# Second-quantile counting steps over seven of a segment's eight maxima, with the first tiles of the output stage prepared in their gaps and by halves

### Which function is being tuned?

```python
def _quant_act_int8(x):
    amax = jnp.maximum(jnp.quantile(jnp.abs(x), 1.0 - 0.005), 1e-5)
    s = 127 / amax
    q = jnp.clip(jnp.round(x * s), -128, 127) / s
    ...
def _quant_w_ternary(w):
    gamma = jnp.mean(jnp.abs(w)) + 1e-5
    q = jnp.clip(jnp.round(w / gamma), -1.0, 1.0) * gamma
    ...
# h: layer norm of x (4096 tokens x 512)
h = _qlinear(h, w1)                       # 4096 x 2048, first quantile
h = jax.nn.gelu(h, approximate=False)
out = _qlinear(h, w2)                     # second quantile, over all 4096 x 2048 values of gelu(h)
x = x + out
```

### Which lines change?

The six steps count only the first seven of each segment's eight values (1792 instead of 2048 columns per engine). The count of the eighth values is split between VectorE and ScalarE, and the scales are worked out before the flag; after a full search they are worked out again. ScalarE loads the Gelu table ahead of the steps, and takes one 512-wide piece of the Gelu of tiles 0 and 1 behind each step's count, the last two pieces behind the Gelu of the quantile. Tile 0 is made into integers, transposed and copied in two halves, and the transposes of tile 1 stand between the two halves of tile 0's product. The order of ScalarE in the first octet becomes: two half copies, Gelu 2, copy 1, Gelu 3, Gelu 4, copy 2, and so on. Semaphore counts rise by one for the extra half.

```diff
...
 Z_SMP = GUESSES + 1
 Z_STEP0 = 2 + 3 * GUESSES
 Z_SAMPLE = CAND2 // 8
+Z_TOP7 = CAND2 // 2 * 7 // 8
 BIG_NEG = -1.0e30
 WSCALE = 64.0
...
         z_sample = cand2[0][:, 0:Z_SAMPLE]
         junk_z = mid_t[:, 1536:1536 + Z_SAMPLE // 2].bitcast(bf16)
+        z_top7 = [at.rearrange("p (s e) -> p s e", e=8)[:, :, 0:7] for at in cand2]
+        z_eighth = [at.rearrange("p (s e) -> p s e", e=8)[:, :, 7] for at in cand2]
         c_zneg, c_zstep, c_zsg, c_zrank, c_zseg = [col(n) for n in range(53, 58)]
         junk2 = piece_t[:, 0:CAND2 // 2].bitcast(bf16)
...
                 load_z(u)
             for u in range(TILES):
                 if OCT <= u < TILES - 4:
-                    sp.wait_ge(S["dve_q2"], u + 1)
+                    sp.wait_ge(S["dve_q2"], u + 2)
                     load_z(u + 4)
                 if u + 4 < TILES:
                     if u >= 4:
...
             for j in range(4, 7):
                 act.wait_ge(st_z[j], 16 * KEPT0)
+            def gelu(v, signal=True):
+                ins = nc.scalar.activation(v, v, ACT.Gelu, scale=c_gelu)
+                if signal:
+                    ins.then_inc(S["act_g2"], 1)
+            def gelu_piece(n):
+                gelu(xs_t[:, GW * n:GW * (n + 1)], signal=n % (HID // GW) == HID // GW - 1)
+            nc.scalar.preload_act_table_set("gelu_and_others")
             for i in range(Z_STEPS):
                 act.wait_ge(S["sel2_thr"], i + 1)
-                nc.scalar.activation(junk2[:, CAND2 // 2:CAND2], cand2[1], ACT.Sign, scale=-1.0,
+                nc.scalar.activation(junk2[:, CAND2 // 2:CAND2 // 2 + Z_TOP7], z_top7[1], ACT.Sign, scale=-1.0,
                                      bias=c_cand, accum_out=cnt_a).then_inc(S["sel2_acnt"], 1)
+                gelu_piece(i)
             act.wait_ge(S["sel2_thr"], Z_STEPS + 1)
+            nc.scalar.activation(junk2[:, CAND2 // 2:CAND2 // 2 + CAND2 // 16], z_eighth[1], ACT.Sign, scale=-1.0,
+                                 bias=c_zt, accum_out=cnt_a).then_inc(S["sel2_acnt"], 1)
             nc.scalar.activation(c_t, c_zt, ACT.Gelu, scale=c_gelu).then_inc(S["sel2_acnt"], 1)
+            for n in range(Z_STEPS, 2 * HID // GW):
+                gelu_piece(n)
             act.wait_ge(S["dve_flag2"], 1)
...
             nc.end_all_ifs()
-            def gelu(v):
-                nc.scalar.activation(v, v, ACT.Gelu, scale=c_gelu).then_inc(S["act_g2"], 1)
-
             def gelu_kept(u):
                 gelu(xs_t[:, HID * u:HID * (u + 1)])
...
             def evacuate_q2T(o, k):
-                act.wait_ge(S["pe_q2"], OCT * o + k + 1)
+                act.wait_ge(S["pe_q2"], OCT * o + k + 2)
                 if k >= 2 or not is_first(o):
                     act.wait_ge(S["pe_y"], OCT * o + k - 1)
                 nc.scalar.copy(q2T[:, k % 2, :, :], q2T_bank(k % 2)).then_inc(S["act_q2"], 1)
-            gelu_kept(0)
-            gelu_kept(1)
-            for k in range(OCT):
+            def evacuate_q2T_half(half):
+                js = slice(half * JT // 2, (half + 1) * JT // 2)
+                act.wait_ge(S["pe_q2"], half + 1)
+                nc.scalar.copy(q2T[:, 0, js, :], q2T_bank(0)[:, js, :]).then_inc(S["act_q2"], 1)
+            for half in range(2):
+                evacuate_q2T_half(half)
+            gelu_kept(2)
+            evacuate_q2T(0, 1)
+            gelu_kept(3)
+            for k in range(2, OCT):
                 if k + 2 < OCT:
                     gelu_kept(k + 2)
                 else:
...
             dve.wait_ge(S["sel2_thr"], 1)
             for i in range(Z_STEPS):
                 step = float(Z_HALF >> i)
-                ts(junk2[:, 0:CAND2 // 2], cand2[0], c_cand, None, ALU.is_ge, ALU.add,
+                ts(junk2[:, 0:Z_TOP7].rearrange("p (s e) -> p s e", e=7), z_top7[0], c_cand, None, ALU.is_ge, ALU.add,
                    accum_out=cnt_d).then_inc(S["sel2_cnt"], 1)
                 ch.link(ts(c_keep, c_zt, step / 2, None, ALU.add))
                 dve.wait_ge(S["sel2_tot"], i + 1)
-                ch.link(ts(c_a, bank[7][:, 0:1], float(RANK2 - P * CAND2 // 4), step, ALU.is_ge, ALU.mult))
+                ch.link(ts(c_a, bank[7][:, 0:1], float(RANK2 - P * Z_TOP7 // 2), step, ALU.is_ge, ALU.mult))
                 if i + 1 < Z_STEPS:
                     tt(c_cand, c_a, c_keep, ALU.add).then_inc(S["sel2_thr"], 1)
                     ch.link(tt(c_zt, c_a, c_zt, ALU.add))
...
                 else:
                     ch.link(stt(c_zt, c_zt, 0.5, c_a, ALU.add, ALU.add))
             dve.sem_inc(S["sel2_thr"], 1)
+            ts(junk2[:, 0:CAND2 // 16], z_eighth[0], c_zt, None, ALU.is_ge, ALU.add, accum_out=cnt_d)\
+                .then_inc(S["sel2_cnt"], 1)
             ch.link(tt(c_f, c_zt, c_lo, ALU.subtract))
             ch.link(ts(c_cond, c_f, 1.0, None, ALU.is_lt))
-            ch.link(ts(c_f, c_f, 2.0 * Z_HALF - 1, c_cond, ALU.is_gt, ALU.max))
-            for half in range(2):
-                eighth = cand2[half].rearrange("p (s e) -> p s e", e=8)[:, :, 7]
-                last = ts(junk2[:, half * CAND2 // 16:(half + 1) * CAND2 // 16], eighth, c_zt, None, ALU.is_ge,
-                          ALU.add, accum_out=cnt16[:, half:half + 1])
-            last.then_inc(S["sel2_cnt"], 1)
+            ch.mark(ts(c_f, c_f, 2.0 * Z_HALF - 1, c_cond, ALU.is_gt, ALU.max))
+            dve.wait_ge(S["sel2_acnt"], Z_STEPS + 2)
+            ch.link(ts(c_a, c_t, QUANT_EPS, None, ALU.max))
+            ch.mark(ts(c_b, c_t, GELU_DIP, c_f, ALU.is_le, ALU.max))
+            ch.mark(stt(c_outs, c_a, 1.0 / QMAX, c_gam2, ALU.mult, ALU.mult))
+            ch.link(nc.vector.reciprocal(c_rec, c_a))
+            ch.link(ts(c_s2, c_rec, QMAX, None, ALU.mult))
             dve.wait_ge(S["sel2_tot"], Z_STEPS + 1)
-            ch.link(ts(c_a, bank[7][:, 0:1], 0.5, None, ALU.is_gt))
-            dve.wait_ge(S["sel2_acnt"], Z_STEPS + 1)
-            ch.link(ts(c_b, c_t, GELU_DIP, None, ALU.is_le))
-            ch.link(tt(c_a, c_a, c_f, ALU.max))
-            ch.link(tt(flag_i[:, 1:2], c_a, c_b, ALU.max))
+            ch.link(ts(flag_i[:, 1:2], bank[7][:, 0:1], 0.5 - P * CAND2 // 32, c_b, ALU.is_gt, ALU.max))
             dve.sem_inc(S["dve_flag2"], 1)
             full = dve.value_load(flag_i[0:1, 1:2], min_val=0, max_val=1)
             with dve.If(full > 0):
...
                     dve.wait_ge(S["full2_tot"], i + 1)
                     fs.link(ts(c_km, bank[7][:, 0:1], float(RANK2), c_cand, ALU.is_ge, ALU.mult))
                     fs.link(tt(c_t, c_t, c_km, ALU.max))
+                fs = Chain(dve, S["full2_step"], 3 * BITS + 1)
+                fs.link(ts(c_a, c_t, QUANT_EPS, None, ALU.max))
+                fs.link(nc.vector.reciprocal(c_rec, c_a))
+                fs.mark(ts(c_s2, c_rec, QMAX, None, ALU.mult))
+                fs.link(stt(c_outs, c_a, 1.0 / QMAX, c_gam2, ALU.mult, ALU.mult))
             nc.end_all_ifs()
-            ch.link(ts(c_a, c_t, QUANT_EPS, None, ALU.max))
-            ch.link(nc.vector.reciprocal(c_b, c_a))
-            ch.link(ts(c_s2, c_b, QMAX, None, ALU.mult))
-            ch.link(stt(c_outs, c_a, 1.0 / QMAX, c_gam2, ALU.mult, ALU.mult))
             dve.sem_inc(S["dve_s2"], 1)
...
                 u = OCT * o + k
                 dve.wait_ge(S["act_g2"], u + 1)
-                fs = Chain(dve, S["q1_step"], GROUPS + 1 + 2 * u)
+                fs = Chain(dve, S["q1_step"], GROUPS + 3 + 2 * u)
                 fs.link(ts(v, v, c_s2, ROUND, ALU.mult, ALU.add))
                 q = q2[:, k % 2, :]
                 if k >= 2 or not is_first(o):
-                    dve.wait_ge(S["pe_q2"], u - 1)
+                    dve.wait_ge(S["pe_q2"], u)
+                fs.link(ts(q, v, ROUND + QMAX, ROUND, ALU.min, ALU.subtract))
+                ts(q, q, QMIN, None, ALU.max).then_inc(S["dve_q2"], 1)
+            def integers_half(half):
+                dve.wait_ge(S["act_g2"], 1)
+                v, q = [at[:, half * HID // 2:(half + 1) * HID // 2] for at in (xs_t, q2[:, 0, :])]
+                fs = Chain(dve, S["q1_step"], GROUPS + 1 + 2 * half)
+                fs.link(ts(v, v, c_s2, ROUND, ALU.mult, ALU.add))
                 fs.link(ts(q, v, ROUND + QMAX, ROUND, ALU.min, ALU.subtract))
                 ts(q, q, QMIN, None, ALU.max).then_inc(S["dve_q2"], 1)
...
                 dve.wait_ge(x1_back[k], 16 * o + 16)
                 stt(x1g[:, k, :], bank[4 + k % 4], c_outs, x1g[:, k, :], ALU.mult, ALU.add).then_inc(S["dve_out"], 1)
-            for k in range(OCT):
+            for half in range(2):
+                integers_half(half)
+            for k in range(1, OCT):
                 integers(0, k, xs_t[:, HID * k:HID * (k + 1)])
                 if k >= 2:
                     tile_out(0, k - 2)
...
                 mm(bank[7][:, 0:1], nhalf_h, cnt_a, start=False, stop=True).then_inc(S["sel2_tot"], 1)
             pe.wait_ge(S["sel2_cnt"], Z_STEPS + 1)
             mm(bank[7][:, 0:1], ones_h, cnt_d, start=True, stop=False)
```

(25 more changed lines are left out.)

### What does the profiler show before the change?

How to read it: one execution, slowest core, us unless ns; L and a number is a source line. 1 busy time by engine, 2 the same in 40 slices (tenths; PEclk the granted TensorE clock), 3 DMA queues, 4 the chain that set the end, 5 groups by cost and what they waited for, 6 DMA issues and landing times.

```text
span 884.1 us, 14187 instructions
## 1 busy us (share of the span) xinstructions
PE 770.7 (87%) x4539; PEld 369.5 (42%) x4582; DVE 727.3 (82%) x1746; ACT 538.1 (61%) x737; POOL 272.3 (31%) x222
## 2 busy tenths in 40 slices
PE   5689999999999999999999984169999806999998
PEld 4363353353443533534534321035444303555554
DVE  7668868789789887897897669859999986888885
ACT  3876347536544564385354356158898667888883
POOL 0222357185374563671853435000111100000000
PEclk9889999999999999999999998569999956999999
DMA  9996113213241142042212304637676006399992
GB/s 275 360 358 191 41 26 129 60 66 80 53 128 24 42 129 49 17 138 53 86 54 54 121 1 120 124 114 281 278 289 245 1 1 250 108 326 370 363 361 78
DMA packets 89642, 129.19 MB, mean 146 GB/s; under 512 B 41933, under 2 KB 61261, under 8 KB 84481
## 3 DMA queue, kind: packets, MB, share of 16 engines
q1 hardware_dynamic: 84896, 113.61, 39.3%
q10 hardware_dynamic: 4705, 15.07, 4.8%
HBM read 65.39 MB, written 47.45 MB: 128 GB/s over the span
## 4 chain that ended last, share of the span: by engine, by line
PE 63%; DVE 25%; issue 6%; ACT 3%; DMA 1%; DVEq 0%; POOL 0%; ACTq 0%; POOLq 0%
PE quad L1920 13%; DVE mid L1414 10%; PE quad L1578 9%; PE quad L1697 8%; DVE m_max L1118 5%; PE quad L1666 4%; PE quad L1671 3%; PE quad L1663 3%; PE quad L1675 3%; PE quad L1910 3%; PE quad L1651 3%; PE quad L1641 3%; PE quad L1615 2%; PE quad L1587 2%; PE quad L1620 2%
## 5 line engine op out<-in xcount | busy, mean ns | idle before, releaser
L712 ACT ACTIVATE wmix<-quad 128x512 f32<-128x512 f32 x160 | 82.5, 632 | 125.5 <-PE quad L1651 124.9
L1920 PE MATMUL quad<-wmix,piece 128*128 128x512 bf16 x496 | 113.9, 383 | 1.0 <-issue 0.2
L1841 PE MATMUL quad<-wmix,stage 128*128 128x512 bf16 x501 | 112.8, 383 | 2.2 <-issue 1.5
L1118 DVE TENSOR_REDUCE m_max<-quad 128x8 f32<-128x1240 f32 x64 | 89.7, 1447 | 7.9 <-PE quad L1620 7.8
L563 POOL TENSOR_TENSOR stage<-late,stage 128x512 f16<-128x512 f32 x32 | 45.8, 1431 | 153.2 <-DVE stage L1141 153.2
L1578 PE MATMUL quad<-wmix,stage 128*128 128x512 f16 x384 | 88.4, 385 | 3.8 <-POOL stage L563 2.5
L1697 PE MATMUL quad<-stage,wmix 128*128 128x512 f16 x336 | 75.0, 379 | 0.0
L1841 PEld LDWEIGHTS quad<-wmix,stage 128*128 128x128 bf16 (+1 forms) x512 | 49.4, 99 | 60.1 <-issue 4.1
L1920 PEld LDWEIGHTS quad<-wmix,piece 128*128 128x128 bf16 x512 | 49.4, 99 | 54.5 <-issue 2.5
L973 ACT COPY piece<-quad 128x2048 bf16<-128x2048 bf16 x32 | 59.5, 1860 | 16.2 <-PE quad L1910 15.9
L1615 PE MATMUL quad<-mask_b,mats 128*128 128x310 bf16 x256 | 48.1, 313 | 18.0 <-DVE m_max L1118 7.8
(11 more groups left out here) (278 smaller groups left out, 1541.3 us busy)
## 6 DMA issues: line engine op xcount, KB each, us to landing
stage<-z_spill SPq DMA_DIRECT2D x24, 1024.0 KB, 7.8
z_spill<-qst SPq DMA_DIRECT2D x24, 512.0 KB, 3.0
z_spill<-piece SPq DMA_DIRECT2D x18, 512.0 KB, 2.6
xs<-in_w ACTq DMA_DIRECT2D x8, 1024.0 KB, 9.9
piece<-in_w SPq DMA_DIRECT2D x16, 512.0 KB, 5.4
x_spill<-xs SPq DMA_DIRECT2D x8, 1024.0 KB, 3.9
qst<-x_spill SPq DMA_DIRECT2D x32, 256.0 KB, 7.6
out<-qst SPq DMA_DIRECT2D x32, 256.0 KB, 7.4
```

What stands on the lines that cost most here:

```text
L712: nc.scalar.activation(PT[:, c % 2, i, :], bank[i], ACT.Exp, scale=SCALE)\
L1118: nc.vector.tensor_reduce(m_maxv[:, t, :, 2 * cp:2 * cp + 2], src.rearrange("p i (c m) -> p i c m", c=2), AX, ALU.max)\
L1841: last = mm(dst[:, n * GW:(n + 1) * GW], hqT[:, k, bass.ds(P * t, P)], w1T[:, k, j * P:(j + per_bank) * P], start=k == 0, stop=k == CC - 1)
L1920: last = mm(bank[4 + k % 4], q2T[:, k % 2, j, :], w2T[:, j, :], start=j == 0, stop=j == JT - 1)
```

### How fast was the old version?

| | us |
|---|---|
| median of 3 runs | 887.08 (886.46 to 888.33) |
| the profiled execution's own time | 885.93 |
| its span | 884.1 |
| PE busy | 770.7 (87%) |
| DVE busy | 727.3 (82%) |
| ACT busy | 538.1 (61%) |

### What happened to the run time?

Run time went down by 0.68%.

| | before | after |
|---|---|---|
| median, us | 886.41 (884.05 to 888.33, 6 runs) | 880.31 (879.25 to 881.80, 6 runs) |
| the profiled execution's own time | 885.93 | 880.67 |
| its span | 884.1 | 878.8 |

The ratio is 0.9932, with a 95% interval of 0.9919 to 0.9946: 6.1 us by the medians, 5.3 us by the spans of the two profiles.

The account below looks back on a forecast made before the run. Short dependent steps (six counts, flag and branch, filling of the last pipeline) were taken to bound the kernel where the change acts, then TensorE's pace. Terms 1.5 + 4.4 = 5.9 us took 887.08 to 881.2 us, range 879.2 to 884.0.

Parts of the forecast that it names:

- Steps: Six counting steps: a 1792-wide count should take 2.1 us instead of 2.35, saving 1.5 us over the six.
- strongest way to the slower side: Counting steps: strided reads by seven of eight cost each count a third more, 0.8 us a step; slower given 0.03.
- 889 us: Whole kernel, if strided reads cost more and the full DMA stretch takes back the earlier start: about 889 us.
- Check, scales and Gelu: Between last step and first integer operation: split eighth counts, scales meanwhile, Gelu done; that operation starts 2.8 us sooner.
- Halves: First products: product 0 starts 4.7 us after the first integer operation, not 8.6; 4.4 us left with check and scales.
- ScalarE's new order: First octet: ScalarE does Gelu 3 and 4 ahead of copy 2, delaying the third product by about 1 us.
- The pace of TensorE: Output stage: TensorE sets the pace, a tile every 4.35 us, and keeps the 4.4 us left at the third product.
- full DMA stretch: Later stretch, transfers at 363 GB/s, share 1.01: not shortened; in the slower case it takes back the earlier start's gain.

### Why was the prediction right?

The forecast was 881.2 us and the kernel took 880.31 us. The main cause of the gain is the shorter chain of dependent steps up to the first integer operation: 1.62 us in the six counting steps and 2.80 us between the last of them and that operation, 4.4 of the 5.3 us between the two profiles. The other term of the forecast, the halves, was mis-sized, and that the total came so near is in part luck: TensorE's clock rose sooner, for which the forecast had no term. From the third product (tile 2's) on, nothing in the long output stage got faster.

- **Steps, forecast 1.5 us.** The six steps went from 19.16 to 17.54 us, 1.62 us. The count of 1792 columns takes 2.08 us where that of 2048 took 2.35 us, so reading seven of every eight values costs nothing extra. The forecast's strongest way to the slower side was that it does, by a third of each count. (Its 889 us isn't worked out: six steps that each take 0.8 us more, less the 1.5 us saved and with nothing left of the earlier start, give 890.4 us.) The pieces of Gelu fit into ScalarE's pause: with the Gelus of tiles 0 and 1 moved behind the flag the steps still took 17.53 us.
- **Check, scales and Gelu, forecast 2.8 us.** The distance from the last step's operation to the first integer operation went from 6.37 to 3.57 us, 2.80 us. The two halves of this were put back one at a time: with the check and the scales as before the distance is 5.20 us (1.63 us more), with the Gelus behind the flag 5.52 us (1.95 us more). The two overlap, which is why they add up to more than 2.80 us.
- **Halves, forecast 1.6 us net (4.4 less 2.8), and this term was mis-sized.** The third product came 18.02 us behind the first integer operation, 0.80 us sooner than the 18.82 us of the kernel before; so 3.6 us of these two parts were left at the third product (2.80 and 0.80), where the forecast said 4.4 us. Product 0 started 5.11 us behind that operation, not 4.7 us, and so 3.52 us sooner than before (8.63 us). Two things took back 2.72 us of it. Between the first and the second product lay 7.31 us instead of 5.84 us, since tile 1's transposes stood inside product 0: 1.47 us, for which the forecast named no figure. And ScalarE's new order, forecast at about 1 us, cost 1.25 us: the third product started 5.60 us behind the second, 4.35 us before. The wait that ended last there was for tile 3's integers, whose Gelu stood behind copy 1 (of tile 1's transposes out of PSUM), and not for copy 2, which the forecast named; copy 2 was done at 746.1 us, the third product's weights came at 746.65 us. With Gelu 3 put ahead of copy 1 the distance was 4.35 us again, which shows that this order is the cause.
- **The 0.80 us are the clock's, not the halves'.** The granted clock of TensorE is at half its full level (1.2 of 2.4 GHz) behind the steps, in which TensorE does almost nothing. It rose 12.2 us behind the first integer operation in the kernel before and 9.9 us behind it in the kernel after. With tile 0 whole again it rose 10.0 us behind it, and the third product came at 17.72 us: 1.10 us sooner than in the kernel before, all of it in product 0 (its 15 recorded matmuls took 4.07 us against 5.17 us), and 0.30 us sooner than with the halves. So at the same clock the halves as changed cost 0.30 us, the 0.80 us are 1.10 us of clock less that, and the median of the kernel with tile 0 whole is the same (880.46 us). With the halves and Gelu 3 ahead of copy 1 the third product came at 16.75 us, 0.97 us sooner than with tile 0 whole, the clock again at 9.9 us: the halves gain there, in the profile (the median, 880.45 us, doesn't show it). With TensorE kept at work during the steps and the tile in halves the clock was full and the mark came at 16.21 us.
- **What decides when the clock rises is open.** In the kernel after and the four variants without that filling it rose 30.8 to 31.1 us behind the start of the first of the six counts, whether the first integer operation stood 21.1, 22.8 or 23.1 us behind it; in the kernel before 37.7 us. Each kernel has one profile, so it isn't shown whether the change itself brings the earlier rise. The page "TensorE: Matmul & The Clock Gate" of the Trainium skill says, in its section "What's actually happening", that the number of slow matmuls at a start varies from run to run of the same kernel. No run here shows that for one kernel; between two kernels it was about four in product 0 with tile 0 whole and about nine before.
- **The pace of TensorE keeps the gain.** From the third product to the end it took 132.13 us before, 132.15 us after, and 132.12 to 132.20 us in every variant. In the kernel after the transfers stood at 359 to 362 GB/s and a share of 1.01 to 1.02 from 795 to 835 us, and this full DMA stretch gave nothing back. In the code each load waits for a tile's integers, so the loads move with the tiles; no run tests this reason.
- The medians fell by 6.1 us and the profiles by 5.3 us; the interval of the ratio (4.8 to 7.2 us of 886.41) holds both, and the forecast 5.9 us.

### What carries over to other kernels?

Where a chain of small dependent steps stands ahead of a stage that one engine paces, cost the chain link by link and the stage once, and fill the pauses of an engine there with work of the stage (a Gelu in pieces, scales worked out ahead of a flag). A microsecond off the chain need not come through whole: putting back 1.63 and 1.95 us of it moved the third product away from the last step by 0.76 and 1.03 us only, since TensorE's clock rose at nearly the same time behind the first count and more of the late work ran at the full clock. Splitting the first tile pays less than its earlier start: 3.52 us at product 0 became a loss of 0.30 us at the third product, and a gain of 0.97 us once Gelu 3 stood ahead of copy 1, because the order of the engine that serves several tiles is set anew. Look which tile's work now stands behind which copy. Where the differences are below one or two microseconds, compare the distances between marks in the profiles, and only between profiles whose clock rises at the same distance, before the medians are believed.

### What did the runs show of the hardware that was not expected?

- The first count started at 706.02 to 708.75 us in the profiles of the six kernels without filling, though the candidates ahead of it are worked out by the same text, and at 705.69 and 709.38 us in the two filled ones, which have the same work ahead of it. That is about as much as any single part of the change is worth, and one reason why most pairs of variants aren't told apart by their medians.
- ScalarE's count of 256 values lying 32 bytes apart took 0.76 us, where its counts of 2048 and 1792 columns (2.00 and 1.79 us, 0.83 ns a column) give about 0.51 us, an estimate. VectorE's count of as many values lying 32 bytes apart took 0.67 us; by its counts of 2048 and 1792 columns (2.35 and 2.08 us, 1.04 ns a column) it should take about 0.48 us, an estimate. So taking every eighth value costs both engines time that taking seven of eight doesn't.
- Filling TensorE with 512-wide matmuls in the pauses of the steps had the granted clock at 1.00 from 718 to 728 us in both kernels (1.00 and 0.75 from 706 to 712 us), but kept it through the first transposes in only one of them (1.00 against 0.76, 0.81 and 0.61). The two have the same filling; what decided it isn't known from these runs.
